# Preparing the first tiles of an attention kernel in a pipeline of ten steps

### What is the reference?

```python
mod = (silu(c) @ wmod).reshape(4, 6, 1, 256)
sa, ca, ga, sb, cb, gb = (mod[:, i] for i in range(6))
ga = (2 * (ga >= 0) - 1) * maximum(abs(ga), 0.25)          # gb likewise
h = layernorm(x) * (1 + ca) + sa
qkv = h @ qkv_w.T + qkv_b                                  # q, k, v by head
q, k = rotate(q, sin, cos), rotate(k, sin, cos)
q = q / maximum(norm(q), 1e-12)                            # k likewise
attn = softmax(q @ k.T * 16 ** -0.5)
x = x + ga * ((attn @ v) @ out_w.T + out_b)
h = layernorm(x) * (1 + cb) + sb
x = x + gb * experts(h)                                    # top 2 of 8, silu gate
```

### What does the change do?

The ten bodies with negative numbers are replaced by ten steps of their own kind (`Start`). In a step several tiles are in work, each at another stage: statistics of tile s+2, layer norm of s+1, transposition and products of s, rotation of s-1, norm and split of s-2, turning of s-3. The rotation of these tiles is done on GpSimd instead of VectorE, the high part of q and k on ScalarE. Products for v go to the banks of the values (psO), those for q and k and two of the four turned groups to the banks of the scores (psS); mvA, veA, rsA, rc and rs_ get two buffers. The modulation products that the first layer norm needs come first, with half of their weights loaded ahead; the others follow in step 1, and their rows are made in step 2. Loads are reordered, and `gates` is done in body 2 instead of ahead of body 0.

```diff
--- before.py
+++ after.py
...
-        mvA = sb("mvA", [P, 2])
-        veA = sb("veA", [P, 1])
-        rsA = sb("rsA", [P, 1])
+        mvA = sb("mvA", [P, 2, 2])
+        veA = sb("veA", [P, 2])
+        rsA = sb("rsA", [P, 2])
...
+        mod = AT[0:B, 1, 0:4, :].rearrange("b s d -> b (s d)")
+        sgn = AT[0:B, 1, 4:6, :]
+        gaB = sb("gaB", [P, B, D])
...
-        ALL = [Body(b) for b in range(-TPB - 2, BODIES + TPB + 1)]
+        ALL = [Body(b) for b in range(BODIES + TPB + 1)]
+        class Start:
+            def __init__(self, s):
+                def tile(t, last):
+                    return t if 0 <= t <= last else None
+                self.s = s
+                self.stats = tile(s + 2, TPB + 1)
+                self.ln = tile(s + 1, TPB + 1)
+                self.proj = tile(s, TPB)
+                self.rope = tile(s - 1, TPB - 1)
+                self.norm = tile(s - 2, TPB - 1)
+                self.turn = tile(s - 3, TPB - 2)
+        STEPS_A = [Start(i) for i in range(STARTS)]
...
         def mod_bank(n):
-            return psO[n][0:B, :] if n < 2 else psS[1][0:B, 0, :]
+            return psS[n][0:B, 1, :]
+        def early(t, i):
+            return t < TPB - 1 and i in (1, 2)
+        def turn_bank(t, i):
+            return psS[i - 1][:, 1, :] if early(t, i) else psM[1][:]
+        def v_bank(t):
+            return psO[t % 2][:, 0:D] if t <= TPB else psM[0][:, 0:D]
+        def qk_bank(t):
+            return psS[t % 2][:, 0, :] if t <= TPB else psM[1][:]
...
+            sp.dma_start(xA[:, 0, :], x_v[:, 0, :]).then_inc(s_xA[0], 16)
+            sp.dma_start(ct[:], cT.rearrange("(k p) b -> p k b", p=P)).then_inc(s_ct, 16)
+            sp.dma_start(wm[:, :, 0:2 * D], wm_v[:, :, 0:2 * D]).then_inc(s_modw[0], 16)
+            sp.dma_start(idn[:], ident).then_inc(s_w, 16)
...
+            sp.dma_start(wm[:, :, 2 * D:6 * D], wm_v[:, :, 2 * D:6 * D]).then_inc(s_modw[1], 16)
...
         @block.scalar
         def _(act):
...
+            def start(w):
+                if w.norm is not None:
+                    t = w.norm
+                    act.wait_ge(a_rope, t + 1)
+                    nc.scalar.activation(rs_[:, t % 2, :, :], rc[:, t % 2, :, :], ACT.Square).then_inc(a_sq, 1)
+                if w.proj is not None:
+                    if w.s == 0:
+                        act.wait_ge(mod_t, 1)
+                    act.wait_ge(a_hT_ps, w.proj + 1)
+                    bat = w.proj // TPB
+                    for k in range(KD):
+                        ins = nc.scalar.activation(hTA[:, k, :], psM[0][:, k * P:(k + 1) * P], ACT.Identity,
+                                                   bias=modT[:, 0, k, bat:bat + 1], scale=modT[:, 1, k, bat:bat + 1])
+                    ins.then_inc(a_hT, 1)
+                if w.norm is not None:
+                    act.wait_ge(a_ss, w.norm + 1)
+                    nc.scalar.sqrt(ss[:], ss[:]).then_inc(a_root, 1)
+                if w.turn is not None:
+                    turned(w.turn, 0)
+                    turned(w.turn, 1)
+                if w.norm is not None:
+                    t = w.norm
+                    act.wait_ge(a_norm, t + 1)
+                    after(act, t_ps, 4 * (t - 1))
+                    for q in range(2):
+                        dst = QK[:, t % 2, q, :, :, :]
+                        full = rc[:, t % 2, q * H:(q + 1) * H, :].rearrange("p h (a d) -> p h a d", a=1).to_broadcast([P, H, 2, HD])
+                        ins = nc.scalar.copy((dst[:, :, 0::2, :], dst[:, :, 0:2, :])[q], full)
+                    ins.then_inc(a_split, 1)
+                if w.turn is not None:
+                    turned(w.turn, 2)
+                    turned(w.turn, 3)
...
+            def turned_rows(t):
+                cos = rp[:, t % TPB:t % TPB + 1, 0, :].to_broadcast([P, 2 * H, HD])
+                sine = rp[:, t % TPB:t % TPB + 1, 1, :].to_broadcast([P, 2 * H, HD])
+                c, s = rc[:, t % 2, :, :], rs_[:, t % 2, :, :]
+                pool.wait_ge(a_qk, t + 1)
+                after(pool, a_split, 2 * (t - 1))
+                nc.gpsimd.tensor_tensor(c, qk[:], cos, ALU.mult)
+                nc.gpsimd.tensor_tensor(s[:, :, 0::2], qk[:, :, 1::2], sine[:, :, 0::2], ALU.mult)
+                nc.gpsimd.tensor_tensor(s[:, :, 1::2], qk[:, :, 0::2], sine[:, :, 1::2], ALU.mult).then_inc(a_turn, 1)
+                pool.wait_ge(a_turn, t + 1)
+                nc.gpsimd.tensor_tensor(c, c, s, ALU.add).then_inc(a_rope, 1)
...
+            def spread(t):
+                pool.wait_ge(a_step, 4 * t + 4)
+                nc.gpsimd.tensor_tensor(veA[:, t % 2:t % 2 + 1], mvA[:, t % 2, 1:2], eps[:], ALU.add).then_inc(a_pool, 1)
+                pool.wait_ge(a_pool, t + 1)
+                nc.gpsimd.tensor_tensor(rsA[:, t % 2:t % 2 + 1], veA[:, t % 2:t % 2 + 1], mhalf[:, 0:1], ALU.pow).then_inc(a_rstd, 1)
+            def start(w):
+                if w.rope is not None:
+                    turned_rows(w.rope)
+                if w.stats is not None:
+                    spread(w.stats)
...
         @block.vector
         def _(dve):
...
             def mod_rows():
                 dve.wait_ge(mod_ps, 2)
-                for n in range(3):
+                for n in range(2):
                     ins = nc.vector.tensor_copy(mod[:, n * 512:(n + 1) * 512], mod_bank(n))
...
             def gates():
-                for i in range(2):
-                    nc.vector.memset(psO[i][:], 0.0)
                 dve.wait_ge(s_modb, 48)
+                dve.wait_ge(s_late, 48)
                 for b in range(B):
                     for k in range(KD):
                         nc.vector.tensor_tensor(wog[:, b, k, :], wo[:, k, :], gaB[:, b, :], ALU.mult)
-                    ins = nc.vector.tensor_tensor(gob[:, b, :], ob, gaB[:, b, :], ALU.mult)
-                ins.then_inc(setup, 2)
+                    ins = nc.vector.tensor_tensor(gob[:, b, :], ob[:], gaB[:, b, :], ALU.mult)
+                ins.then_inc(gates_set, 1)
...
+            def low_qk(t):
+                dve.wait_ge(a_split, 2 * t + 1)
+                for q in range(2):
+                    full, high, low = parts(t, q)
+                    ins = nc.vector.tensor_tensor(low, full, QK[:, t % 2, q, :, 0:1, :].to_broadcast([P, H, 2, HD]), ALU.subtract)
+                ins.then_inc(a_split, 1)
+            def squares(t):
+                if t < TPB:
+                    dve.wait_ge(a_sq, t + 1)
+                else:
+                    dve.wait_ge(p_sq, t - TPB + 1)
+                nc.vector.tensor_reduce(ss[:], rs_[:, t % 2, :, :], AX.X, ALU.add).then_inc(a_ss, 1)
+            def stats(t):
+                dve.wait_ge(s_xA[t % 2], 16 * (t // 2) + 16)
+                nc.vector.bn_stats(bnA[:], xA[:, t % 2, :]).then_inc(a_step, 1)
+                variance(a_step, t, bnA, mvA[:, t % 2, :], dfA)
+            def normed(t):
+                dve.wait_ge(a_rstd, t + 1)
+                after(dve, a_hT_ps, t)
+                nc.vector.tensor_scalar(xnA[:], xA[:, t % 2, :], mvA[:, t % 2, 0:1], rsA[:, t % 2:t % 2 + 1],
+                                        ALU.subtract, ALU.mult).then_inc(a_xn, 1)
+            def add_v(t):
+                dve.wait_ge(a_v_ps, t + 1)
+                nc.vector.tensor_tensor(V[:, t % VRING, :, 0:HD], v_bank(t).rearrange("p (h d) -> p h d", h=H),
+                                        qkvb[:, 2 * D:3 * D].rearrange("p (h d) -> p h d", h=H), ALU.add).then_inc(a_v, 1)
+            def add_qk(t):
+                dve.wait_ge(a_qk_ps, t + 1)
+                after(dve, a_rope, t)
+                nc.vector.tensor_tensor(qk[:].rearrange("p h d -> p (h d)"), qk_bank(t), qkvb[:, 0:2 * D],
+                                        ALU.add).then_inc(a_qk, 1)
+            def start(w):
+                if w.norm is not None:
+                    squares(w.norm)
+                if w.ln is not None:
+                    normed(w.ln)
+                if w.norm is not None:
+                    dve.wait_ge(a_root, w.norm + 1)
+                    nc.vector.reciprocal(inv[:], ss[:]).then_inc(a_inv, 1)
+                    norm_qk(w.norm)
+                if w.proj is not None:
+                    if w.s == 0:
+                        dve.wait_ge(s_w, 16 * 5)
+                    add_v(w.proj)
+                if w.norm is not None:
+                    low_qk(w.norm)
+                if w.proj is not None:
+                    add_qk(w.proj)
+                if w.stats is not None:
+                    stats(w.stats)
...
+            dve.wait_ge(setup, 3)
+            normed(0)
+            for w in STEPS_A:
+                if w.s == 2:
+                    mod_rows()
+                start(w)
+            dve.wait_ge(a_v, TPB + 1)
+            for n in range(2):
+                ins = nc.vector.memset(psO[n][:], 0.0)
+            ins.then_inc(o_zero, 1)
             for w in ALL:
-                if w.b == -TPB - 1:
-                    mod_rows()
```

(191 more changed lines are left out.)

145 lines of the change are left out of this document (40 added, 105 removed).

### Where does the old version spend its time?

The page is one execution under the profiler, slowest core; times in us unless marked ns, Lnnn a source line. Parts: engine busy times, 40 slices in busy tenths (PEclk is TensorE's granted clock), DMA queues, the critical chain, the costliest instruction groups (busy, mean ns, idle before and its releaser), DMA issues. The chain is left out here.

```text
span 1583.0 us, 32059 instructions
## 1 busy us (share of the span) xinstructions
PE 1341.3 (85%) x12332; PEld 886.9 (56%) x12332; DVE 1007.3 (64%) x1825; ACT 981.6 (62%) x1127; POOL 592.8 (37%) x625
## 2 busy tenths in 40 slices
PE   5545999999999999999732599999999999999950
PEld 2222333344444443433321488888888888888840
DVE  3555555666666665322449578777777778787738
ACT  1224888777777777999202466667666666667632
POOL 0002555677777776121324322323232222323124
PEclk9677999999999999999755799999999999999985
DMA  4000000000000000000116375766666575657536
GB/s 146 11 10 7 8 8 8 15 28 25 28 28 28 28 22 22 22 25 28 53 49 232 115 251 200 243 221 234 230 217 241 206 255 195 250 212 234 171 112 226
DMA packets 108676, 183.79 MB, mean 116 GB/s; under 512 B 7716, under 2 KB 82468, under 8 KB 108584
## 3 DMA queue, kind: packets, MB, share of 16 engines
q1 hardware_dynamic: 101096, 162.06, 29.4%
q0 software_dynamic: 7488, 20.46, 4.1%
HBM read 159.66 MB, written 22.83 MB: 115 GB/s over the span
## 5 line engine op out<-in xcount | busy, mean ns | idle before, releaser
L327 ACT ACTIVATE EX<-psS 128x1024 f32<-128x1024 f32 x512 | 501.8, 1025 | 121.3 <-PE psS L644 110.6
L1275 PE MATMUL psG<-xh,wh 128*128 128x256 f16 x1248 | 341.0, 273 | 3.7 <-issue 2.3
L1275 PE MATMUL psG<-xh,wl 128*128 128x256 f16 x1248 | 341.0, 273 | 0.0
L1275 PE MATMUL psG<-xl,wh 128*128 128x256 f16 x1248 | 340.9, 273 | 0.0
L672 PE MATMUL psO<-EX,V 128*17 128x256 f32 x4096 | 272.6, 384 | 0.0
L1156 DVE SCALAR_TENSOR_TENSOR wl<-wf,wh 128x2048 f16<-128x2048 f32 x117 | 266.8, 2281 | 0.0
L948 ACT ACTIVATE wh<-wf 128x2048 f16<-128x2048 f32 x117 | 223.6, 1912 | 0.0
L644 PE MATMUL psS<-QT,KT 64*128 64x512 f16 x1024 | 194.2, 388 | 15.9 <-issue 10.0
L969 ACT ACTIVATE sg<-psG 128x512 f32<-128x512 f32 x156 | 93.2, 597 | 175.4 <-PE psG L1275 175.4
L1259 PE MATMUL psY<-wh,hh 128*128 128x256 f16 x624 | 170.2, 273 | 3.0 <-issue 3.0
L1259 PE MATMUL psY<-wl,hh 128*128 128x256 f16 x624 | 170.1, 273 | 0.0
(11 more groups left out here) (191 smaller groups left out, 1878.1 us busy)
## 6 DMA issues: line engine op xcount, KB each, us to landing
wf<-w SPq DMA_DIRECT2D x117, 1024.0 KB, 8.2
wf<-ys_dram SPq DMA_DIRECT2D x16, 512.0 KB, 5.9
xA<-x SPq DMA_DIRECT2D x32, 128.0 KB, 2.1
xC<-x SPq DMA_DIRECT2D x32, 128.0 KB, 2.2
x_dram<-x SPq DMA_DIRECT2D x32, 128.0 KB, 1.7
h_dram<-h SPq DMA_DIRECT2D x32, 128.0 KB, 1.7
X<-x_dram SPq DMA_DIRECT2D x1, 4096.0 KB, 14.8
y<-X SPq DMA_DIRECT2D x8, 512.0 KB, 3.4
```

The lines of the kernel that those rows point to most:

```text
L327: nc.scalar.activation(EX[:, n % EXN, :], psS[n % 2][:].rearrange("p h q -> p (h q)"), ACT.Exp, scale=SCALE).then_inc(b_exp, 1)
L1275: mm = nc.tensor.matmul(psG[p % 2][:, g, n, :], (wh, wl)[a][:, u, n, k * F + f * P:k * F + (f + 1) * P], (xh, xl)[b][:, u, k, :], start=(k ...
```

### How fast was the old version?

| | before |
|---|---|
| time, median of 3 runs | 1588.72 us (1584.02 to 1589.69) |
| time of the profiled execution | 1585.26 us |
| its span on the core | 1583.0 us |
| TensorE (PE) busy | 1341.3 us, 85% |
| VectorE (DVE) busy | 1007.3 us, 64% |
| ScalarE (ACT) busy | 981.6 us, 62% |
| GpSimd (POOL) busy | 592.8 us, 37% |
| granted TensorE clock, mean | 0.919 of full |

### What was expected?

Before the first exponential a chain passing one tile from engine to engine was taken to bound the kernel. First exponential at 95 instead of 145.4 us gains 50, gates cost 3: 47 us gained, 1542 us, range 1528 to 1557.

### Faster or slower?

Change in run time: -2.4%.

| | before | after |
|---|---|---|
| time, median | 1586.37 us (4 runs, 1583.82 to 1589.69) | 1548.43 us (4 runs, 1546.79 to 1548.79) |
| ratio | | 0.9758, 95% interval 0.9733 to 0.9782 |
| span of the profiled execution | 1583.0 us | 1545.0 us |
| first transposition of a tile | 21.14 us | 11.12 us |
| last of the nine transpositions ahead of attention | 126.61 us | 77.04 us |

The kernel is 2.4% faster. The first exponential comes 47.5 us earlier, the end only 38.0 us earlier. The first number splits into 10.0 us of an earlier start, 39.6 us in the eight steps (65.9 us from the first to the ninth transposition instead of 105.5) and 2.1 us lost behind the ninth (20.9 us to the first exponential instead of 18.8). Then 8.4 us are given back within attention and 1.1 us in the experts.

The account below looks back on a forecast made before the run.

Parts of the forecast that it names:

- no engine was full: Before the first exponential, per step of 13.2 us, TensorE is busy 6.8, VectorE 8.3 and ScalarE 3.6 us.
- First transposition at 11 us: At the kernel's start: only the small first group of modulation products stands ahead, so it comes at about 11, not 21.14 us.
- TensorE as the pace of a step: In the steps before attention: TensorE stays at 6.8 us, plus 0.8 for handing the tile to ScalarE and back: 7.6 us.
- Eight steps of 7.6 and one stall of 10 us by the modulation: Preparation before attention: steps take 61 us; remaining modulation products and rows inside the pipeline stall it once by some 10.
- 13 us from the last transposition to the first exponential: End of the preparation: the last two steps, zeroing and table load were to take 13 us.
- Gate products: Third main body of attention: about 5 us of VectorE work holds up TensorE by perhaps 3 us.
- Everything later shifts along: After the first exponential and the gates: the same work, only shifted earlier, leaving 47 us gained.
- Slower through engines locking each other in order: Steps before attention: in-order queues keep a step at 14.5 us, modulation stall and gates add 15: 1598 us; slower 0.02.

### Why the time fell as forecast, and where the forecast's terms were off

The main cause of the measured gain is the order of the preparation: each of ten steps works on several tiles at different stages, instead of passing one tile through every engine in turn. With the old two banks and the rotation back on VectorE, so that mainly this order and the earlier start were left, the kernel took 1561.2 us against 1585.4 before, 24 of the 38 us; eight steps took 77.8 us instead of 105.5. The move of the high part to ScalarE was left in that run too; it was not tested alone and could be at most 6 of these 27.7 us, an estimate from its 0.76 us per tile on VectorE. The idle banks (those of scores and values, which attention does not use yet) add 12 to 13 us, but only behind the new order: taken out of the changed kernel, the first exponential came 11.9 us later and the time rose from 1548.4 to 1561.9 us; put alone into the kernel before, it took 1585.5 us against 1585.6. The rotation on GpSimd adds nothing: back on VectorE the kernel took 1546.9 us and reached the first exponential 4.3 us earlier. The earlier start gives 10 us at the front (first transposition at 11.12 us instead of 21.14); some 5 of them go again into the modulation products that now run inside the steps (an estimate, from the third of the terms below).

The forecast was 1542 us with a range of 1528 to 1557; 1548.4 was measured, inside the range. The gain was forecast at 47 us and measured at 38. That no engine was full and that overlapping the tiles would shorten the steps held; which engine then sets the pace did not. That the first exponential came close to its forecast is luck in part: an error of 5 us one way and one of 8 us the other offset each other. The terms one by one:

- First transposition at 11 us: held, 11.12.
- TensorE as the pace of a step, at 6.8 us of work and 7.6 us in all: missed. VectorE set it, at 8.37 us. TensorE's share fell to about 5.1 us per step, at a granted clock of 0.90 instead of 0.72. VectorE's did not fall from 8.3 to 5.7 but to 7.0, because three of its operations are held up while GpSimd rotates. With the rotation back on VectorE they fell from 1349, 950 and 1032 ns (layer norm, norm of q and k, low part) to 404, 692 and 688. The forecast took the rotation, 2.2 us per step, off VectorE and left out what the two engines cost each other. The trace of the kernel before showed it: there the same layer norm took 413 ns ahead of attention, where VectorE rotates, and 983 ns on average beside attention, where GpSimd does. The Trainium skill, page "SBUF — State Buffer", section "Who interferes with whom", has VectorE and GpSimd share a pair of ports as an exclusive lock: a VectorE operation that is in a two-port mode, or has two inputs in SBUF while GpSimd reads SBUF, contends with GpSimd, and the later one blocks. By that rule the trace agrees for the norm of q and k, which has two inputs in SBUF, and for the addition for v, which has one and took 0.41 us beside a GpSimd product as without it; the layer norm, started 0.07 us behind a GpSimd product, ended 0.15 us behind it, and that it was in such a mode no run shows.
- Eight steps of 7.6 and one stall of 10 us by the modulation, 71 us together: 65.9 were measured. Steps were longer in the steady part, but the first two took only 6.7 and 7.6 us, and between the additions of q and k of tiles 1 and 2 (24.97 and 38.14 us) stood 13.2 us, a stall of about 5, not 10.
- 13 us from the last transposition to the first exponential: mis-sized, 20.9, the largest error of a single term. In the pipeline a tile is transposed 11.3 us ahead of its addition of q and k (77.04 and 88.34 us), and the last step, the zeroing of the value banks and a table load of 1.28 us on ScalarE follow. This error and the one before it offset each other: first exponential forecast at 95 us, measured at 97.9.
- Gate products (VectorE's products of output weights and gates) in the third of the 32 attention bodies, 3 us: mis-sized, and the largest error that nothing offset. That body took 26.85 us from its first exponential to that of the next body (136.23 and 163.08 us), 7.4 us more than the 19.4 of its neighbours. They were priced at 5 us of VectorE, of which some would hide; in fact they took 7.25 us (138.66 to 145.91), since the first of them ran beside GpSimd's work (two took 2.06 us beside its rotation, 1.59 beside its squares and 0.75 alone), and they stood ahead of the shift and scale of the tile that TensorE needs next, for which TensorE stood 5.5 us. With the products spread over four bodies, in a place where VectorE had waited 1.27 us for TensorE, the body was back at 19.5 us and the kernel at 1539.8 us.
- Everything later shifts along: nearly. Between attention bodies 22 and 24 another 1.5 us were lost; the record of the granted clock has half clock for 6.8 us there instead of 3.4. The experts, the stage behind attention, took 1.1 us longer.
- Slower through engines locking each other in order, 1598 us: did not come. In no run with the new order did the steps settle above 10.5 us.

### What carries over to other kernels?

A preparation in which no engine is full is a question of order first: let each engine's program in a step serve several tiles, and only then give the products banks of their own, since banks without the order brought nothing here. Work moved from VectorE to GpSimd is not free for VectorE: here 2.2 us moved cost 1.9 us of stretch. Look for a stage in which GpSimd already does that work, and read there how long VectorE's operations take beside it. Work that is put off to a later stage should go where its engine waits, in small pieces, not ahead of what another engine is waiting for.

### What did the runs show of the hardware that was not expected?

- A VectorE layer norm of 128x256 (one tensor and two scalars per partition) took 404 ns while GpSimd did not rotate and 1349 ns beside a GpSimd product of 128x512. The addition for v, out of PSUM (411 and 417 ns), and the reciprocal of 128x32 (340 and 353 ns), which also ran beside GpSimd's products in the changed kernel, took the same with and without them.
- The granted clock over the eight steps was 0.72 before and 0.90 in the changed kernel. With parts of the change taken back it was 0.74 (old two banks), 0.80 (old two banks and rotation on VectorE) and 0.84 (rotation on VectorE); with the idle banks alone in the kernel before it was 0.65. Shorter steps mostly went with a higher clock, but not always: the shortest steps, with the rotation on VectorE (63.2 us for eight), had 0.84. What sets it these runs do not show. The same four matmuls for q and k took 1.88 us at full clock and 3.48 us where it was mostly half (0.54 on average).
- The experts, untouched by every kernel here, took 823.1 and 824.2 us in the profiles before and after and 826.8 to 827.7 us in the five runs that take a part of the change back, move it or apply it alone. In the former two the clock's record has one stretch of 122.9 us at half clock soon behind attention, in the five 126.3 us and another 3.4 us near the end. Differences of 3 us between these kernels are therefore not read as an effect of their edits.
